# Norm by token ahead of the experts, a reordered head, and zero matmuls ahead of the first scores

### Which function is being tuned?

```python
def _layernorm(x, eps=1e-05):
    m = jnp.mean(x, axis=-1, keepdims=True)
    v = jnp.var(x, axis=-1, keepdims=True)
    return (x - m) / jnp.sqrt(v + eps)

# x: (4, 256, 128), ctx: (4, 1601, 128); 16 heads of 8
x = x + xattn0(_layernorm(x), ctx)     # LN of both sides, rotary, distance bias, softmax, gate
x = x + tanh(_layernorm(x) @ W @ A1 @ A2 + bias)
x = x + xattn1(_layernorm(x), ctx)     # softmax(q k / sqrt(8)) v, then @ wo.T + bo
x = x + experts(_layernorm(x))

def experts(x):                        # E = 8 experts, K = 2 chosen
    scores = jnp.maximum(x @ gate_W + gate_b, 1e-4)
    p = jax.nn.softmax(scores, axis=-1)
    _, topk_idx = jax.lax.top_k(p, 2)
    topk_mask = jax.nn.one_hot(topk_idx, 8).sum(-2) > 0
    w = jnp.maximum(p, 0.1)
    w = w / jnp.take_along_axis(w, topk_idx, axis=-1).sum(-1, keepdims=True)
    comb = jnp.where(topk_mask, w, 0)
    y = jnp.einsum('bsd,edf->bsef', x, expert_W) + expert_b
    return jnp.einsum('bsef,bse->bsf', y, comb) / 2
```

### What was edited?

The norm ahead of the experts is taken by token: x is turned by TensorE, VectorE takes mean and variance of each token, and the gate and expert weights are centred once, so that the products run on x itself and 1/deviation multiplies the results. Five steps of the expert schedule become fewer. In the tail, the expert products of the last batch go to the four banks of the scores and stand before the choice, ScalarE weighs half of them, the reciprocal of the softmax sums is read straight from PSUM, and the check of these sums and the final decision stand later in VectorE's order. In the head, loads and the orders on GpSimd, VectorE and ScalarE are changed. TensorE multiplies zeros 33 times (14, 3, 3 and 3, 6, 4) at places ahead of the first scores, each into a bank of the scores.

```diff
-    steps = (8, 10, 11, 13, 14, 24, 25, 27, 30)
+    steps = (8, 10, 22, 24, 26, 29)
...
+            def centre_experts():
+
+                pe.wait_ge(expert_in, 16 * N_EXPERT)
+                fill(LOW, "gate_w")
+                pe.matmul(ps[:, LOW, 0:E], centre[:], gw[:], start=True, stop=True).then_inc(made[LOW], 1)
+                for i, bank in enumerate((HIGH, LOW)):
+                    fill(bank, "expert_w", i)
+                    pe.matmul(ps[:, bank, :], centre[:], ew[:, 4 * i:4 * i + 4, :].rearrange("p e d -> p (e d)"), start=True, stop=True)\
+                      .then_inc(made[bank], 1)
+
+            def expert(b, t, banks):
+                for i, bank in enumerate(banks):
+                    last = pe.matmul(ps[:, bank, :], x[:, b * SQ + 128 * t:b * SQ + 128 * t + 128],
+                                     ew[:, 4 * i:4 * i + 4, :].rearrange("p e d -> p (e d)"), start=True, stop=True)
+                    last.then_inc(made[bank] if bank in made else last_made, 1)
...
+            def keep_busy(n):
+
+                for i in range(n):
+                    pe.matmul(ps[:, i % 2, :], zeros[:], zeros[:].unsqueeze(1).broadcast_to((128, 4, 128)),
+                              start=True, stop=True, skip_group_check=True)
+
+            pe.wait_ge(zeroed, 1)
+            keep_busy(14)
             centre_weights()
+            keep_busy(3)
...
             for k in range(KEY_STEPS[0]):
                 keys(0, 0, k)
+                keep_busy(3)
             pe.wait_ge(rs_ready, 2)
             spread_rstd(5, 1).then_inc(r_spread, 1)
-            for k in range(2):
-                keys(0, 1, k)
+            keys(0, 1, 0)
+            keep_busy(6)
             for c in range(2):
                 sample(0, c)
             turn_maxima(0)
-            keys(0, 1, 2)
+            for k in (1, 2):
+                keys(0, 1, k)
+
+            keep_busy(4)
             for u in range(2):
                 scores(u)
...
             pick(NJ - 1)
-            for k in range(4):
+            for k in range(2):
+                experts(NB - 1, k)
+            for t in range(TT):
+                expert(NB - 1, t, (2 * t, 2 * t + 1))
+            for k in (2, 3):
                 experts(NB - 1, k)
...
+            load_tokens(1)
             pool.memset(power[:], -0.5).then_inc(power_set, 1)
             pool.memset(qst[:].rearrange("p s h n -> p (s h n)").bitcast(F32), 0.0).then_inc(zero_rows, 1)
             pool.wait_ge(power_set, 1)
             power_of(*CHUNKS[0])
+            pool.memset(v1s[:].rearrange("p s t h c -> p (s t h c)"), 1.0).then_inc(values_set, 1)
             x_power(0, 0, 2)
             ones_of_keys(0, 0, H8 // 2)
+            power_of(*CHUNKS[1])
+            ones_of_values(0)
+            all_parts(0)
             for n in (2, 3):
                 load_tokens(n)
-            power_of(*CHUNKS[1])
...
             take_sums(NJ - 1)
-            finish(NJ - 1)
             project(NB - 1)
+            token_norm(NB - 1)
+            check_sums(NJ - 1)
+            choose(NB - 1)
+            weigh_last()
             decide()
-            choose(NB - 1)
-            weigh(NB - 1)
```

More of the change, by code:

```diff
@@ L252, in main_path @@
         first_made, first_seen = sem("first_sample"), sem("first_maxima")
+        (e_stats, e_aggr, e_var, gw_centred, last_made, last_scaled, last_sum, y_done) = (sem(n) for n in (
+            "e_stats", "e_aggr", "e_var", "gate_w_centred", "last_made", "last_scaled", "last_sum", "y_done"))
         least_ready, lowest_ready = sem("least_ready"), sem("lowest_ready")
@@ L290, in centre_weights @@
                 pe.wait_ge(centre_in, 16)
[L291 removed]
+                pe.matmul(ps[:, LOW, :], centre[:], w0s.rearrange("p i d -> p (i d)"), start=True, stop=True)\
                   .then_inc(made[LOW], 1)
@@ L519, in experts @@
                     pe.wait_ge(seen[LOW], side.of(LOW, "o1", b))
[L520 to L527, removed]
+                    fill(HIGH, "xt", b)
+                    for t in range(TT):
+                        last = pe.matmul(ps[:, HIGH, 128 * t:128 * t + 128], x[:, b * SQ + 128 * t:b * SQ + 128 * t + 128], ident[:],
+                                         start=True, stop=True)
+                    last.then_inc(made[HIGH], 1)
+                    pe.wait_ge(gw_centred, 1)
                     fill(LOW, "gate", b)
                     for t in range(TT):
-                        last = pe.matmul(ps[:, LOW, E * t:E * t + E], xn[:, b * SQ + 128 * t:b * SQ + 128 * t + 128], gw[:],
+                        last = pe.matmul(ps[:, LOW, E * t:E * t + E], x[:, b * SQ + 128 * t:b * SQ + 128 * t + 128], gw[:],
                                          start=True, stop=True)
                     last.then_inc(made[LOW], 1)
-                elif k == 5:
-                    pe.wait_ge(gate_step, GATE_STEPS * (b + 1))
+                elif k == 2:
+                    pe.wait_ge(gate_step, GATE_STEPS * b + 17)
                     fill(HIGH, "comb", b)
@@ L542, in experts @@
                     for t in range(TT):
[L543 to L546, removed]
+                        last = pe.matmul(ps[:, LOW, 128 * t:128 * t + 128], comb_t[:, 128 * t:128 * t + 128], eb[:], start=True, stop=True)
                     last.then_inc(made[LOW], 1)
                 else:
[L549 to L554, removed]
+                    for bank in (LOW, HIGH):
+                        fill(bank, "expert", b, k - 4)
+                    expert(b, k - 4, (LOW, HIGH))
             def beside(j, slot):
@@ L623, in _ @@
             pick(NJ - 1)
-            for k in range(4):
+            for k in range(2):
+                experts(NB - 1, k)
+            for t in range(TT):
+                expert(NB - 1, t, (2 * t, 2 * t + 1))
+            for k in (2, 3):
                 experts(NB - 1, k)
             pe.wait_ge(least_ready, 1)
[L627 to L630, removed]
+            fill(HIGH, "least")
+            pe.transpose(ps[0:1, HIGH, 0:128], least[:], ident[:]).then_inc(made[HIGH], 1)
         @block.sync
@@ L716, in store_output @@
                 for t in range(TT):
-                    sp.wait_ge(seen[HIGH], side.of(HIGH, "expert", b, t))
+                    if b < NB - 1:
+                        sp.wait_ge(seen[HIGH], side.of(HIGH, "expert", b, t))
+                    else:
+                        sp.wait_ge(y_done, t + 1)
                     at = b * SQ + 128 * t
@@ L729, in load_bias @@
                 sp.dma_start(G["bias_g"][:, t0:t1, :], G["bias_q"][:, t0:t1, :]).then_inc(bias_in[n], 16)
-            for n in range(2):
-                load_tokens(n)
+            load_tokens(0)
             sp.dma_start(xtok[:, 0:2, :], G["x_tok"][:, 0:2, :]).then_inc(xtok_in, 16)
@@ L883, in load_tokens, with ones_of_values, all_parts, second_parts @@
                     pool.dma_start(tok[0:LAST, KT - 1, :], G["ctx"][0, SK - LAST:SK]).then_inc(tok_in[n], 16)
+            def ones_of_values(slot):
+                pool.memset(v[:, slot].rearrange("p t h c -> p (t h c)"), 1.0).then_inc(values_set, 1)
+            def all_parts(n):
+                w = CHUNK_KEYS[n][1] - CHUNK_KEYS[n][0]
+                pool.wait_ge(seen[LOW], side.of(LOW, "k0", 0, n))
+                pool.tensor_tensor(ka[:, n, 0:w], ka[:, n, 0:w], kb[:, 0:w], ALU.add).then_inc(k0_full, 1)
+                pool.wait_ge(k0_full, n + 1)
+                if n == 0:
+                    pool.tensor_copy(kp0[:, n, 0, 0:w], ka[:, n, 0:w]).then_inc(hi0, 1)
+                pool.wait_ge(hi0, n + 1)
+                pool.tensor_tensor(ka[:, n, 0:w], ka[:, n, 0:w], kp0[:, n, 0, 0:w], ALU.subtract).then_inc(rest0, 1)
+                pool.wait_ge(rest0, n + 1)
+                if n == 0:
+                    pool.tensor_copy(kp0[:, n, 1, 0:w], ka[:, n, 0:w]).then_inc(mid0, 1)
+                pool.wait_ge(mid0, n + 1)
+                pool.tensor_tensor(kp0[:, n, 2, 0:w], ka[:, n, 0:w], kp0[:, n, 1, 0:w], ALU.subtract).then_inc(lo0, 1)
+            def second_parts(n):
+                w = CHUNK_KEYS[n][1] - CHUNK_KEYS[n][0]
+                pool.wait_ge(seen[HIGH], side.of(HIGH, "k1", 0, n))
+                pool.tensor_tensor(k1[:, n, 0:w], k1[:, n, 0:w], kp1[:, n, 0, 0:w], ALU.subtract).then_inc(rest1, 1)
+                pool.wait_ge(mid1, n + 1)
+                pool.tensor_tensor(kp1[:, n, 2, 0:w], k1[:, n, 0:w], kp1[:, n, 1, 0:w], ALU.subtract).then_inc(lo1, 1)
+            load_tokens(1)
             pool.memset(power[:], -0.5).then_inc(power_set, 1)
@@ L888, in _ @@
             power_of(*CHUNKS[0])
+            pool.memset(v1s[:].rearrange("p s t h c -> p (s t h c)"), 1.0).then_inc(values_set, 1)
             x_power(0, 0, 2)
             ones_of_keys(0, 0, H8 // 2)
+            power_of(*CHUNKS[1])
+            ones_of_values(0)
+            all_parts(0)
             for n in (2, 3):
                 load_tokens(n)
-            power_of(*CHUNKS[1])
[L894 to L900, removed]
+            second_parts(0)
```

(86 more changed lines are left out.)

54 lines of the change are left out of this document (29 added, 25 removed).

### Where does the old version spend its time?

How to read it: one execution, slowest core, us unless ns; L and a number is a source line. 1 busy time by engine, 2 the same in 40 slices (tenths; PEclk the granted TensorE clock), 3 DMA queues, 4 the chain that set the end, 5 groups by cost and what they waited for, 6 DMA issues and landing times.

```text
span 634.5 us, 15144 instructions
## 1 busy us (share of the span) xinstructions
PE 556.4 (88%) x6326; PEld 275.4 (43%) x6326; DVE 288.6 (45%) x711; ACT 430.9 (68%) x486; POOL 181.0 (29%) x204
## 2 busy tenths in 40 slices
PE   2658879999899999999999989999999999999643
PEld 1444444545444554455554444434434443443230
DVE  5643846564775336642521252233444353432433
ACT  1225646776767777686869988998699869878300
POOL 4784834566568125750010001000010000000000
PEclk9658999999999999999999999999999999999856
DMA  7382482638656612561920292067028310000000
GB/s 188 81 262 101 132 274 75 177 111 243 188 162 181 222 27 48 155 232 37 186 86 28 66 199 81 5 159 162 6 58 176 94 35 28 2 1 10 1 0 12
DMA packets 42379, 68.13 MB, mean 107 GB/s; under 512 B 10651, under 2 KB 32275, under 8 KB 42306
## 3 DMA queue, kind: packets, MB, share of 16 engines
q1 hardware_dynamic: 33858, 41.28, 24.9%
q0 software_dynamic: 6144, 24.58, 11.7%
q10 hardware_dynamic: 2304, 1.25, 0.8%
HBM read 35.20 MB, written 18.83 MB: 85 GB/s over the span
## 4 chain that ended last, share of the span: by engine, by line
PE 55%; issue 14%; ACT 10%; DVE 7%; DMA 6%; POOL 4%; SPq 2%; ACTq 1%; POOLq 0%; DVEq 0%
PE ps L437 20%; PE ps L421 11%; ACT probs L953 9%; PE ps L415 7%; DMA ctx_tokens<-in_ctx 4%; PE ps L361 3%; PE ps L552 2%; DMA out_sums<-in_x_tok 1%; SPq L679 1%; PE ps L486 1%; PE ps L353 1%; DMA mask_q<-in_mask 1%; PE ps L473 1%; PE ps L479 1%; PE ps L355 1%
## 5 line engine op out<-in xcount | busy, mean ns | idle before, releaser
L953 ACT ACTIVATE probs<-ps 124x1024 f32<-124x1024 f32 (+1 forms) x416 | 399.7, 1024 | 107.7 <-PE ps L421 105.9
L437 PE MATMUL ps<-probs,values 124*9 124x256 f32 (+1 forms) x3328 | 219.5, 382 | 2.3 <-DVE out_sums L1283 2.2
L421 PE MATMUL ps<-q_side,k_side 63*124 63x256 bf16 (+1 forms) x1664 | 163.0, 281 | 13.0 <-ACT probs L953 11.2
L421 PEld LDWEIGHTS ps<-q_side,k_side 63*124 63x124 bf16 (+1 forms) x1664 | 97.0, 132 | 87.4 <-ACT probs L953 58.6
L437 PEld LDWEIGHTS ps<-probs,values 124*9 124x9 f32 (+1 forms) x3328 | 71.0, 90 | 93.3 <-issue 39.0
L415 PE MATMUL ps<-bias_g,bias_w 64*124 64x512 bf16 (+1 forms) x416 | 86.4, 412 | 11.2 <-ACT probs L953 8.0
L864 POOL TENSOR_TENSOR post_rstd<-post_rstd,power 128x2 f32<-128x2 f32 x12 | 8.4, 704 | 166.4 <-DVE post_rstd L1331 166.4
L415 PEld LDWEIGHTS ps<-bias_g,bias_w 64*124 64x124 bf16 (+1 forms) x416 | 27.7, 130 | 54.6 <-ACT probs L953 30.8
L810 POOL DMA_DIRECT2D mask_q<-in_mask x16 | 8.9, 556 | 135.1 <-DVE checks L1259 114.2
L1200 DVE SCALAR_TENSOR_TENSOR k_swapped<-ps,beta_products,k_sin_sb 32x496 f32<-32x496 f32 (+2 forms) x64 | 40.4, 631 | 0.9
L1269 DVE TENSOR_REDUCE sample_max<-ps 128x8 f32<-128x512 f32 x32 | 20.5, 686 | 40.2 <-PE ps L381 40.2
(11 more groups left out here) (196 smaller groups left out, 535.8 us busy)
## 6 DMA issues: line engine op xcount, KB each, us to landing
k_side<-k_scratch SPq DMA_DIRECT2D x24, 400.2 KB, 8.9
k_side<-k_parts SPq DMA_DIRECT2D x48, 124.0 KB, 2.4
k_scratch<-k_parts POOLq DMA_DIRECT2D x16, 372.0 KB, 4.5
v_scratch<-values POOLq DMA_DIRECT2D x4, 936.0 KB, 9.4
values<-v_scratch SPq DMA_DIRECT2D x4, 936.0 KB, 14.4
v_scratch<-v POOLq DMA_DIRECT2D x12, 288.0 KB, 4.1
mask_q<-in_mask POOLq DMA_DIRECT2D x8, 400.5 KB, 3.9
mask_q<-in_mask POOLq DMA_DIRECT2D x8, 400.0 KB, 3.6
```

Source lines behind the costliest of these rows:

```text
L421: last = pe.matmul(ps[0:width, bank, SQ * i:SQ * (i + 1)], kst[rows, j % 2, 2 * g + i, at], qst[rows, j % 2, 2 * g + i, :], start=not bias ...
L437: last = pe.matmul(ps[32 * i:32 * i + VC, ACC + g // 2, SQ * (g % 2):SQ * (g % 2) + SQ], v[0:rows, j % 2, t, h, :], p[0:rows, u % 4, SQ * ...
L953: act.activation(p[0:rows, u % 4, :], ps[0:rows, s:s + 2, :].rearrange("p a n -> p (a n)"), ACT.Exp)\
```

### How long did it take before?

| what | value |
|---|---|
| median of three runs | 635.01 us |
| profiled execution, its own time | 636.33 us |
| its span | 634.5 us |
| TensorE busy | 556.4 us (88%) |
| VectorE busy | 288.6 us (45%) |
| ScalarE busy | 430.9 us (68%) |
| GpSimd busy | 181.0 us (29%) |
| TensorE busy from 200 to 300 us | 97.77 of 100 us, granted clock 1.00 |
| TensorE busy from 20 to 50 us | 19.04 of 30 us, granted clock 0.50 |
| TensorE busy from 600 to 620 us | 10.80 of 20 us, granted clock 0.50 |

### What was predicted before the run?

It took TensorE (97.77 of 100 us busy) to bound the loop, and a chain through all engines, TensorE at half clock, the head and tail. 635 - 10.2 - 2.5 - 4 gave about 618 us, range 611 to 625.

### Faster or slower?

New time over old: 0.9637, so faster.

The changed kernel takes 611.98 us (median of four runs, 611.29 to 616.41), the kernel before in the same comparison 635.8 us: a ratio of 0.9637, with a 95% interval of 0.9574 to 0.970. It is faster by 3.6%. The span of the profiled execution went from 634.5 to 609.3 us, 25.2 us shorter.

The account below looks back on a forecast made before the run.

Parts of the forecast that it names:

- The tail: From the reciprocal's start to the last addition, 29.8 us in series: 1.3, 3.4 and 5.5 us gained, together 10.2.
- The output projection: Tail: the reciprocal starts ahead of the copies and checks of the sums, about 1.3 us gained.
- From the projection to the gate scores: Tail: gate scores no longer wait for mean, deviation, variance, power and spread; about 4.5 us for 7.9, 3.4 gained.
- From the gate scores to the last addition: Tail: expert products run under the choice, ScalarE takes half the weighing; 12.4 us for 17.9, 5.5 gained.
- The loop: Three batches lose a mean, variance, spread and part of the base, gain a turn; less the centring, net 2.5 us gained.
- the centring: Loop: centring the experts costs about 2 us once.
- The head: Ahead of the loop: about 2 us from the new orders and 2 us from the zeros, net 4 us gained.
- The first scores: Head: later tokens' descriptors leave the chain and first key parts skip a GpSimd-ScalarE handover; scores 3 to 4 us earlier.
- The new orders: Head: spreads still wait for a power behind much GpSimd work, so only about 2 us reach the loop.
- The zeros: Head: 0.51 us each at half clock, mostly in waits; if they lift the clock, 2 us more gained.
- the spreads of 1/deviation: Head: these spreads (3.75 us) and the work beside them gain 2 us if the zeros lift the clock.
- The stated way to the other side: Head: 33 zeros, 17 us at half clock, stand in the chain, the clock does not rise; about 639 us.

### Why was the prediction right?

The forecast was 618 us with a range of 611 to 625; measured are 612.0, near the fast end. The main cause of the gain is the tail: 11.6 of the 25.2 us by which the span fell. The time from the last gathering of sums to the last addition went from 32.16 to 20.51 us, and with the new tail and the norm by token alone, on the old head and without zeros, it was 21.03 us and the kernel took 623.67 us against 637.0. The rest is 9.4 us in the loop and 3.9 in the head. The tail was argued rightly; the loop was forecast at about a quarter of what it gave, and the head's sum came out partly by luck, as its steps did not come as forecast.

- **The tail, forecast at 10.2 us, gave 11.6.** The mechanism was as argued. The output projection starts 1.0 us sooner behind the last gathering, since the reciprocal (1.76 us) comes ahead of copies and checks; 1.3 was forecast. From the projection to the gate scores it is 5.35 us in place of 9.64, so 4.3 gained where 3.4 was forecast. From the gate scores to the last addition it is 11.54 in place of 17.87, so 6.3 gained where 5.5 was forecast: the expert products are done when the choice ends, and ScalarE weighs its half in 2.17 us. No run separates these two, nor the earlier reciprocal; they are read from the timelines. Part of the surplus may be clock: TensorE was granted 0.84 from 590 to 600 us, where it had 0.50 in the old tail from 600 to 620.
- **The loop, forecast at 2.5 us net, gave 9.4, and this is the step that failed.** Two sizes were off. Each of the three expert batches in the loop, whose nine steps became six, gave 2.3 to 2.4 us, where the forecast's 2.5 net and 2 for the centring leave 1.5; and the attention with the centring of the expert weights took 2.3 us more, where 2 was forecast: 4.7 us net. The rest, 4.7 us in the first attention, was not in the sum at all. The change moves the second centring of x from slot 21 of the first attention to slot 33 (`CENTRE_X_AT`), and the forecast put nothing down for it. In the old slot TensorE waits 2.84 us for VectorE to empty a side bank and then runs at half clock (94.48 us in the kernel before: 2.04 us for the two products that take 1.10 in the new slot). With only the old slots of the centring and its old place in VectorE's order put back in the changed kernel, the stretch from the loop's first keys to the turned maxima takes 69.1 us again, against 64.45, with the new head and the zeros in place.
- **The head, forecast at 4 us, gave 3.9, but not by the steps named.** The first scores were to come 3 to 4 us earlier and came 0.2 us earlier (41.01 and 40.79): the order for the last transfer that they wait for stood 2.8 us sooner, and the scores started 5.68 us behind it in place of 3.09. The new orders were to bring 2 us to the loop; in the changed kernel without its zeros the loop's first keys come at 52.72 us for 54.33 before, so they brought 1.6. In the profile of a second kernel without zeros, on the same head, the keys come at 53.91, so this term is 0.4 to 1.6 us.

  The zeros were to bring 2 us and brought 2.3 (first keys at 50.43 with them and 52.72 without; 2.9 in the second pair of profiles). But the spreads of 1/deviation that were to run faster took 3.37 us for 3.75, with a granted clock of 0.50 from 42.9 us on; what the zeros give is that the loop's first units run at full clock. In the four profiles with zeros the clock is up for the loop at 45.6 to 47.2 us, in the four without at 51.2 to 53.7 us. Two kernels without zeros were slower than their twins, 617.47 against 611.98 us and 615.74 against 613.57; 3.0 us of the first difference are a fall of the clock in the second attention, which also comes with zeros. Added to the kernel before, the zeros gave nothing that the medians show (637.55 and 637.0 us), although one profile had the loop 2.3 us early.
- **A cost that was not foreseen.** Reading the reciprocal straight from PSUM holds the bank of the numerators for the 1.76 us of the reciprocal, and in the second attention TensorE waits 1.56 us for that bank. In three of four profiles of kernels with this order the granted clock fell to 0.50 for almost 7 us behind the wait, and the attention took 82.7 to 82.8 us in place of 79.7. With the copies ahead of the reciprocal everywhere but in the tail, the wait was gone and this fall did not appear in either of two profiles, nor in the two profiles of kernels with the old order; but the kernel took 613.57 us, no less. In its profile the clock fell in the fifth attention, behind a wait of 1.6 us of TensorE that is 0.4 us in the changed kernel.
- **The stated way to the other side**, 33 zeros standing in the chain with the clock not rising, did not come. The first 14 held the product of the centred weights from 5.66 us, where it starts without zeros, to 6.16, but it then took 1.02 us in place of 2.04; and the first scores came at 40.79 us, for 41.01 before. They came at 38.75 us in the changed kernel without zeros, but at 41.21 and 41.67 us in the other two kernels compared without and with zeros, so the traces do not show that the zeros delay them. A zero product took 0.43 us at half clock and 0.21 at full, not the 0.51 of the forecast.

What stays open: how often the clock falls behind a given wait, and why zeros that end at 40 us bring forward the rise of the clock that comes at 46 us. One fall is some 3 us, and four runs do not give its rate, so medians 2 to 3 us apart do not rank these kernels.

### What carries over to other kernels?

Where a tail is a chain of small steps, put every product that doesn't need the decision ahead of it, into banks that the loop has left; here the stretch behind the gate scores fell from 17.87 to 11.54 us, with ScalarE's half of the weighing in it. A wait of TensorE costs more than its length when the clock falls behind it; that happened in all four profiles with the wait of 2.84 us and in three of four with the one of 1.56 us: look for a helper step put into a slot where its bank isn't free yet, and move the slot before touching the arithmetic. A slow operation that reads PSUM itself, like a reciprocal, saves a copy in a tail and blocks a shared bank in a loop, so the same step may want two orders.

### What did the runs show that was not expected?

- The reciprocal of 128x256 took 1.76 us on VectorE, from PSUM or from SBUF, four times the 0.42 us of a product or a copy of that size.
- The column of the granted clock reads 1.00 in the first microseconds of a span, yet the spacing there is that of half clock: the weight loads of the first ten zero products start 0.43 us apart (1.41, 1.83, 2.26 us and on), those of the same products at full clock 0.21 us apart (5.51 and 5.73 us). The Trainium skill, page "TensorE: Matmul & The Clock Gate", section on the HAM clock gate, says that the default state is the throttled one and that activity releases it; the spacing agrees, and the column doesn't.
- Two kernels with the same work in the second attention took 79.7 and 82.7 us for it, with the same waits of TensorE (3.75 us in all), and a difference only in the granted clock behind one of them.
